# Attention products reordered with 1024 instead of 1152 columns, and an expert mask that spans all 128 rows

**Profiler page.** How to read it: one execution, slowest core, us unless ns; L and a number is a source line. 1 busy time by engine, 2 the same in 40 slices (tenths; PEclk the granted TensorE clock), 3 DMA queues, 4 the chain that set the end, 5 groups by cost and what they waited for, 6 DMA issues and landing times.

```text
span 571.5 us, 11703 instructions
## 1 busy us (share of the span) xinstructions
PE 532.9 (93%) x2527; PEld 366.3 (64%) x2527; DVE 438.1 (77%) x1060; ACT 353.9 (62%) x995; POOL 254.8 (45%) x349
## 2 busy tenths in 40 slices
PE   2999999999999999999999856999999999999996
PEld 1666666767676666666766544666667666666763
DVE  6689998999999989999899978465655555555554
ACT  2446777777777777787777553455555555555543
POOL 4467878788878786878788521000000000000000
PEclk9999999999999999999999958899999999999999
DMA  7700000000000000000000010000101000000001
GB/s 205 206 2 1 27 13 37 37 37 0 37 37 37 0 37 37 37 0 37 37 37 10 29 74 0 1 19 19 37 0 37 18 18 18 18 18 18 18 19 37
DMA packets 24889, 18.65 MB, mean 33 GB/s; under 512 B 2316, under 2 KB 20647, under 8 KB 24871
## 3 DMA queue, kind: packets, MB, share of 16 engines
q1 hardware_dynamic: 24870, 18.44, 10.2%
HBM read 5.85 MB, written 4.19 MB: 18 GB/s over the span
## 4 chain that ended last, share of the span: by engine, by line
PE 52%; POOL 19%; issue 18%; ACT 4%; DVE 3%; POOLq 1%; SPq 1%; DMA 0%; ACTq 0%; DVEq 0%
POOL kv L379 14%; PE ps_c L500 5%; PE ps_q L607 3%; PE ps_i L607 3%; PE ps_a L462 3%; PE ps_s L637 2%; PE ps_c L637 2%; PE ps_t L623 2%; PE ps_a L623 2%; PE ps_t L607 2%; PE ps_q L608 2%; PE ps_a L607 2%; PE ps_q L609 2%; PE ps_t L608 2%; PE ps_s L640 2%
## 5 line engine op out<-in xcount | busy, mean ns | idle before, releaser
L500 PE MATMUL ps_c<-kv,tri 128*128 128x360 f32 (+1 forms) x384 | 142.6, 491 | 0.0
L379 POOL TENSOR_TENSOR kv<-qk,v_aug 128x1152 f32<-128x1152 f32 x64 | 139.4, 2178 | 5.3 <-DVE qk L945 5.3
L954 DVE TENSOR_TENSOR prod<-ps_c,qk 128x360 f32<-128x360 f32 (+1 forms) x192 | 98.7, 541 | 1.0 <-PE ps_c L500 0.9
L1199 DVE TENSOR_TENSOR hid_lo<-hid,hid_hi 128x512 fp32r<-128x512 f32 x78 | 54.0, 693 | 44.6 <-ACT hid_hi L858 43.6
L858 ACT ACTIVATE hid_hi<-hid 128x512 fp32r<-128x512 f32 x80 | 50.4, 630 | 59.1 <-DVE hid L1185 56.2
L1003 DVE TENSOR_REDUCE red<-prod 128x144 f32<-128x1152 f32 x64 | 86.1, 1345 | 0.0
L500 PEld LDWEIGHTS ps_c<-kv,tri 128*128 128x128 f32 x384 | 64.2, 192 | 29.3 <-issue 15.1
L462 PE MATMUL ps_a<-w_qkv,hT 128*128 128x384 f32 x128 | 53.8, 503 | 0.0
L1185 DVE TENSOR_TENSOR hid<-silu_g,ps_i 128x512 f32<-128x512 f32 x40 | 27.5, 687 | 29.5 <-PE ps_i L609 29.4
L735 ACT ACTIVATE xn<-x_all,nmr,rstd 128x128 f32 (+1 forms) x64 | 31.5, 493 | 20.6 <-POOL nmr L365 20.6
L945 DVE SCALAR_TENSOR_TENSOR qk<-e_qk,ps_a 128x256 f32<-128x256 f32 x64 | 26.8, 419 | 22.6 <-ACT e_qk L749 22.5
(11 more groups left out here) (225 smaller groups left out, 1283.1 us busy)
## 6 DMA issues: line engine op xcount, KB each, us to landing
x_all<-in_L_attn_x_dram SPq DMA_DIRECT2D x8, 512.0 KB, 6.8
h_hi<-hi_w SPq DMA_DIRECT2D x16, 256.0 KB, 2.3
h_lo<-lo_w SPq DMA_DIRECT2D x16, 256.0 KB, 2.4
out_dram<-x_all SPq DMA_DIRECT2D x16, 256.0 KB, 2.3
wmod_sb<-in_L_wmod_dram SPq DMA_DIRECT2D x1, 384.0 KB
raw_g<-L_ffn_expert_gate_w_dram SPq DMA_DIRECT2D x1, 256.0 KB
raw_u<-n_L_ffn_expert_up_w_dram SPq DMA_DIRECT2D x1, 256.0 KB
raw_d<-L_ffn_expert_down_w_dram SPq DMA_DIRECT2D x1, 256.0 KB
```

The lines of the kernel that those rows point to most:

```text
L379: nc.gpsimd.tensor_tensor(kv[:, c2 % 2, :].rearrange("p (h m d) -> p h m d", h=HEADS, m=HV), k_b.broadcast_to(shape), v_b.broadcast_to(shape),
L500: mm(ps_c[k][:, 0:(h1 - h0) * w], tri[:], kv[:, c3 % 2, h0 * w:h1 * w], start=True, stop=True).then_inc(s["C_done"], 1)
L954: V.tensor_tensor(prod[:, h0 * w:h1 * w].rearrange("p (h m d) -> p h m d", m=HV, d=HD), ps_c[k][:, 0:heads * w].rearrange("p (h m d) -> p ...
L1199: V.tensor_tensor(hid_lo[:, j % 2, :], hid[:, j % 2, :], hid_hi[:, j % 2, :].bitcast(F32), ALU.subtract).then_inc(s["lo_done"], 1)
```

**Old kernel.**

| what | value |
|---|---|
| median of three runs | 567.82 us |
| the profiled execution | 573.23 us, span 571.5 us |
| granted PE clock, mean over the span | 0.978 |
| busy, share of span | PE 93%, DVE 77%, PEld 64%, ACT 62%, POOL 45% |
| attention, 40 to 200 us (160 us) | PE 156.04, DVE 149.68, POOL 127.22, ACT 119.98 us busy |
| experts, 400 to 560 us (160 us) | PE 160.00, PEld 107.30, DVE 90.39, ACT 86.68, POOL 0 us busy |
| chain that ended last | PE 52%, POOL 19%, issue 18%, ACT 4%, DVE 3% |

**Reference program.**

```python
h = layernorm(x) * (1 + ca) + sa
q, k = elu(h @ Wq + bq) + 1, elu(h @ Wk + bk) + 1; v = h @ Wv + bv    # 16 heads of 8
s[t] = sum over t' <= t of outer(k[t'], v[t'])                        # 8 x 8, per head
z[t] = sum over t' <= t of k[t']
values[t] = (q[t] @ s[t]) / (q[t] . z[t] + 1e-6)                      # per head
x = x + ga * (values @ Wo + bo)
h = layernorm(x) * (1 + cb) + sb
# 8 experts of 64 hidden units, 2 of them chosen per token, and a shared expert of 128
x = x + gb * (sum over e of where(token chose e, mlp_e(h) * wmean[e], 0) + shared_mlp(h))
```

**Change tried.** There are two parts. In the attention part, the products of k and v are laid out in the order m, head, d in place of head, m, d; POOL no longer multiplies the column of ones (1024 columns in place of 1152), and the sums of k come from a fourth matmul of 128 columns that reads k directly. The three banks now hold 384 columns each. PE's third bank also waits until `val` of the chunk before is made, and the rows of `w_o` are permuted by eight loads in place of one. In the expert part, `pick`, `sel_w` and `selT` have 128 rows or columns in place of 8, zero beyond the eighth, so that the mask product and the small transposes use all of the array.

```diff
-THIRDS = [(0, 6), (6, 11), (11, 16)]
+KV8 = HEADS * HD * HD
+BANKW = KVW // 3
...
-        pick = sb("pick", [E, UNITS - 1, 2, I], BF16)
+        pick = sb("pick", [P, UNITS - 1, 2, I], BF16)
...
-        sel_w = sr("sel_w", [P, 2, 4 * E], BF16)
+        sel_w = sb("sel_w", [P, 2, 4, P], BF16)
...
-        v_aug = sa("v_aug", [P, 4, HEADS, HV])
-        kv = sa("kv", [P, 2, KVW])
+        v_aug = sa("v_aug", [P, 4, HV, HEADS])
+        kv = sa("kv", [P, 2, KV8])
...
-        selT = sb("selT", [E, 2, 512], BF16)
+        selT = sb("selT", [P, 2, 512], BF16)
...
-            load(w_o[:], wo, w_loaded)
+            for m in range(HD):
+                load(w_o[m * HEADS:(m + 1) * HEADS, :], wo.rearrange("(h m) n -> m h n", m=HD)[m], w_loaded)
...
-                    k_b = qk[:, c2 % 4, P:2 * P].rearrange("p (h o d) -> p h o d", h=HEADS, o=1)
-                    v_b = v_aug[:, c2 % 4].rearrange("p h (m o) -> p h m o", o=1)
-                    shape = [P, HEADS, HV, HD]
-                    nc.gpsimd.tensor_tensor(kv[:, c2 % 2, :].rearrange("p (h m d) -> p h m d", h=HEADS, m=HV),
+                    k_b = qk[:, c2 % 4, P:2 * P].rearrange("p (o h d) -> p o h d", h=HEADS, o=1)
+                    v_b = v_aug[:, c2 % 4, 0:HD, :].rearrange("p m (h o) -> p m h o", o=1)
+                    shape = [P, HD, HEADS, HD]
+                    nc.gpsimd.tensor_tensor(kv[:, c2 % 2, :].rearrange("p (m h d) -> p m h d", h=HEADS, m=HD),
                                             k_b.broadcast_to(shape), v_b.broadcast_to(shape),
                                             ALU.mult).then_inc(s["kv_done"], 1)
...
-                    for k, (h0, h1) in enumerate(THIRDS):
+                    for k in range(3):
                         wait_count(pe, "qm_done", 3 * n - 2 + k)
-                        w = HD * HV
-                        mm(ps_c[k][:, 0:(h1 - h0) * w], tri[:], kv[:, c3 % 2, h0 * w:h1 * w],
-                           start=True, stop=True).then_inc(s["C_done"], 1)
+                        if k == 2:
+                            wait_count(pe, "norm_done", n - 1)
+                        w = BANKW if k < 2 else KV8 - 2 * BANKW
+                        last = mm(ps_c[k][:, 0:w], tri[:], kv[:, c3 % 2, k * BANKW:k * BANKW + w],
+                                  start=True, stop=True)
+                        if k == 2:
+                            last = mm(ps_c[k][:, w:BANKW], tri[:], qk[:, c3 % 4, P:2 * P], start=True, stop=True)
+                        last.then_inc(s["C_done"], 1)
...
-            pe.wait_ge(w_loaded, 128)
+            pe.wait_ge(w_loaded, 128 + 16 * (HD - 1))
...
-                    last = nc.tensor.transpose(ps_m[:].bitcast(BF16)[0:E, ts(j, P)], sel_w[:, t, ts(j, E)], ident_b[:])
+                    last = nc.tensor.transpose(ps_m[:].bitcast(BF16)[:, ts(j, P)], sel_w[:, t, j, :], ident_b[:])
...
-                    A(v_aug[:, c1 % 4, :, 0:HD], ps_a[:, 2 * P:3 * P].rearrange("p (h m) -> p h m", m=HD),
+                    A(v_aug[:, c1 % 4, 0:HD, :].rearrange("p m h -> p h m"), ps_a[:, 2 * P:3 * P].rearrange("p (h m) -> p h m", m=HD),
...
-                A(selT[:, t, :], ps_m[0:E, 0:256].bitcast(BF16), ACT.Copy).then_inc(s["selT_done"], 1)
+                A(selT[:, t, :], ps_m[:, 0:256].bitcast(BF16), ACT.Copy).then_inc(s["selT_done"], 1)
...
-                        V.tensor_tensor(prod[:, h0 * w:h1 * w].rearrange("p (h m d) -> p h m d", m=HV, d=HD),
-                                        ps_c[k][:, 0:heads * w].rearrange("p (h m d) -> p h m d", m=HV, d=HD),
-                                        qk[:, c3 % 4, h0 * HD:h1 * HD].rearrange("p (h o d) -> p h o d", o=1, d=HD)
-                                        .broadcast_to([P, heads, HV, HD]), ALU.mult).then_inc(s["qm_done"], 1)
+                        V.tensor_tensor(prod[:, cols].rearrange("p (m x) -> p m x", x=P),
+                                        ps_c[k][:, 0:BANKW].rearrange("p (m x) -> p m x", x=P),
+                                        qk[:, c3 % 4, 0:P].rearrange("p (o x) -> p o x", o=1)
+                                        .broadcast_to([P, BANKW // P, P]), ALU.mult).then_inc(s["qm_done"], 1)
```

More of the change, by code:

```diff
@@ L136, in adaln_block @@
         bias_parts = sa("bias_parts", [P, 3 * P], BF16)
-        eps_parts = sa("eps_parts", [P, HEADS, HV], BF16)
+        eps_parts = sa("eps_parts", [P, FV], BF16)
         gabo = sa("gabo", [B, D])
@@ L406, in _ @@
                                          base=0, pattern=[[1, P]], channel_multiplier=-1))
-            hm = head_mask[:].rearrange("p (h m) -> p h m", m=HV)
+            hm = head_mask[:].rearrange("p (m h) -> p h m", m=HV)
             made(nc.gpsimd.memset(head_mask[:], 1.0))
@@ L506, in step @@
                         wait_count(pe, "s_read", 7 * b3 + c3)
-                        mm(ps_s[:, 0:FV], qk[:, c3 % 4, P:2 * P], v_aug[:, c3 % 4].rearrange("p h m -> p (h m)"),
+                        mm(ps_s[:, 0:FV], qk[:, c3 % 4, P:2 * P], v_aug[:, c3 % 4].rearrange("p m h -> p (m h)"),
                            start=(c3 == 0), stop=True, skip_group_check=True).then_inc(s["ktv_done"], 1)
@@ L550, in step @@
                     wait_count(pe, "add_done", n)
-                    last = mm(ps_i[:, 0:FV], ones_b[:], eps_parts[:].rearrange("p h m -> p (h m)"),
+                    last = mm(ps_i[:, 0:FV], ones_b[:], eps_parts[:],
                               start=True, stop=(c3 == 0))
@@ L914, in _ @@
             V.memset(ones_b[:], 1.0)
+            V.memset(sel_w[:], 0.0)
             V.memset(v_aug[:], 1.0)
@@ L950, in times_q @@
                     if valid(n):
-                        h0, h1 = THIRDS[k]
-                        heads, w = h1 - h0, HV * HD
+                        cols = slice(k * BANKW, (k + 1) * BANKW)
                         dve.wait_ge(s["C_done"], 3 * n + k + 1)
-                        V.tensor_tensor(prod[:, h0 * w:h1 * w].rearrange("p (h m d) -> p h m d", m=HV, d=HD),
-                                        ps_c[k][:, 0:heads * w].rearrange("p (h m d) -> p h m d", m=HV, d=HD),
-                                        qk[:, c3 % 4, h0 * HD:h1 * HD].rearrange("p (h o d) -> p h o d", o=1, d=HD)
-                                        .broadcast_to([P, heads, HV, HD]), ALU.mult).then_inc(s["qm_done"], 1)
+                        V.tensor_tensor(prod[:, cols].rearrange("p (m x) -> p m x", x=P),
+                                        ps_c[k][:, 0:BANKW].rearrange("p (m x) -> p m x", x=P),
+                                        qk[:, c3 % 4, 0:P].rearrange("p (o x) -> p o x", o=1)
+                                        .broadcast_to([P, BANKW // P, P]), ALU.mult).then_inc(s["qm_done"], 1)
                 prev_pairs = c % 2 == 1 and (is_reg or b < B)
@@ L973, in step @@
                     mean_var(((c - 1) // 2 + 1) % 2, lo, hi)
-                num = nd[:].rearrange("p (h m) -> p h m", m=HV)
+                num = nd[:].rearrange("p (m h) -> p m h", m=HV)
                 wait_count(dve, "red_done", min(n, NCH) if isinstance(n, int) else n)
@@ L982, in step @@
                     wait_count(dve, "norm_done", v)
-                    V.reciprocal(rec, num[:, :, HD]).then_inc(s["rec_done"], 1)
+                    V.reciprocal(rec, num[:, HD, :]).then_inc(s["rec_done"], 1)
                 times_q(2)
@@ L987, in step @@
                     wait_count(dve, "valT_ps", v - 1)
-                    V.tensor_tensor(val[:, c4 % 2, :].rearrange("p (h m) -> p h m", m=HD), num[:, :, 0:HD],
-                                    rec.rearrange("p (h o) -> p h o", o=1).broadcast_to([P, HEADS, HD]),
+                    V.tensor_tensor(val[:, c4 % 2, :].rearrange("p (m h) -> p m h", m=HD), num[:, 0:HD, :],
+                                    rec.rearrange("p (o h) -> p o h", o=1).broadcast_to([P, HD, HEADS]),
                                     ALU.mult).then_inc(s["norm_done"], 1)
@@ L1037, in _ @@
             V.tensor_tensor(condT[:, 2, :], ps_t[:, 0:B], condT[:, 1, :], ALU.mult).then_inc(s["setup_dve"], 1)
-            dve.wait_ge(w_loaded, 128)
+            dve.wait_ge(w_loaded, 128 + 16 * (HD - 1))
             V.tensor_scalar(bias_row[0:1, 0:2 * P], bias_row[0:1, 0:2 * P], 1.0, None, ALU.add)\
@@ L1053, in _ @@
                     for k, part in enumerate(EPS_PARTS):
-                        last = V.memset(eps_parts[32 * k:32 * k + 1, :, HD:HV], part)
+                        last = V.memset(eps_parts[32 * k:32 * k + 1, HD * HEADS:FV], part)
                     last.then_inc(s["dve_const"], 1)
@@ L1176, in _ @@
                     for q in range(2):
-                        V.tensor_copy(sel_w[:, q, :], sel_m1[:, ts(q, 4 * E)]).then_inc(s["selw_done"], 1)
+                        V.tensor_copy(sel_w[:, q, :, 0:E], sel_m1[:, ts(q, 4 * E)]
+                                      .rearrange("p (j e) -> p j e", e=E)).then_inc(s["selw_done"], 1)
             assert steps[0] == CHOICE_OPS
@@ L1238, in expert_row @@
                         no = b * 2 + 2 + t
```

(4 more changed lines are left out.)

**Forecast.** The prediction took PE alone to bound the expert part, and DVE and PE to be both nearly full in attention. Its sum was 568 - 19 - 2.5 + 2 - 1 = 547.5 us, stated as 547 us, range 538 to 558.

**After the run.** Faster: a run takes 3.2% less time than it did.

The changed kernel took 550.7 us (median of four, 549.52 to 551.54) where the kernel before took 568.42 us: a ratio of 0.9682, 95% interval 0.9651 to 0.9713, so 17.7 us less. The profiled execution took 551.5 us.

What follows compares the result with a forecast made beforehand.

Steps and rivals of the forecast that it cites:

- PE sets the pace of the expert part: Expert part, 400 to 560 us: PE alone sets the pace, busy for all 160 us, DVE and ACT at about 55%.
- The mask product loses 0.30 us, 64 times, 19 us: Expert part: the full-array mask removes 0.30 us of unhidden weight loads around each of 64 mask products, 19 us.
- The small transposes give 2 to 3 us: Sixteen groups of small transposes, which show gaps similar to the mask product's, were put at 2 to 3 us.
- The rival: the gaps come from the change between fp32r and bf16: Gaps come from the type change, not the eight rows, and stay: about 574 us; slower by over 1% had chance 0.06.
- Attention nearly cancels out: POOL's shorter product gives some 5 us, the fourth matmul takes 3 to 6: Attention part: POOL's product falls from 2.18 to about 1.95 us, some 5 us; the fourth matmul's weight loads cost 3 to 6.
- Seven more loads delay the start by up to 2.3 us, of which 2 were counted: Start of the kernel: seven more loads, about 0.33 us of issue each, delay it by up to 2.3 us.

**Why the prediction was right.**

The forecast was 547 us with a range of 538 to 558; 550.7 us was measured. **The main cause of the gain is that the mask product has 128 rows: with 8 rows it opened gaps of 0.28 us in PE's queue, 64 times.** With the full-array mask alone on the kernel before, the time was 547.97 us, 20.3 us less; with the mask product alone put back to 8 rows in the changed kernel it was 567.24 us, 16.5 us more.

- *PE sets the pace of the expert part.* Right: PE was busy for all 155 us from 385 to 540 us of the changed kernel too, and the shorter steps went straight into the time. A pair of tiles went from 26.81 to 24.20 us.
- *The mask product loses 0.30 us, 64 times, 19 us.* Right in kind, slightly too large. By the pitch of 0.24 us that the prediction itself gives, its three steps of 0.99 us exceed it by 0.27 us, 17 us in all, and not by 0.30. With 8 rows the three steps took 0.97 to 0.99 us at every place, with 128 rows 0.69 to 0.71 us. That is 0.28 us a product, 18 us, as is the time over pairs of tiles; the medians give 16.5 us. The prediction read the gaps as weight loads that are not hidden. For the load behind the mask product the trace agrees: with 128 rows it starts while the mask product runs, with 8 rows only 0.31 us later; whether the late load makes the gap or comes of it, the records do not tell. The load of the mask product itself is recorded level with its own product in both kernels, so that half of the reading is not shown by the load records. The Trainium skill, in "TensorEngine Tiling (Array Packing)", section "Tiling Modes", says that a change of the tiling mode drains the engine; if an 8-row product runs in another mode than its 128-row neighbours, there is one change before it and one behind it. The steps up to the mask product and behind it agree with that, 0.33 and 0.32 us in place of 0.23; the next step, 0.33 us too, is one more than two changes account for by themselves, and no record names the mode, so the drain itself is not shown.
- *The small transposes give 2 to 3 us.* Right: with only the product back at 8 rows a pair of tiles took 26.47 us against 26.81 before, 0.17 us for each of 16 groups, 2.7 us. The steps around a group, 0.97 us with 8 columns and 0.76 with 128, would make it 0.21 us, 3.4 us.
- *The rival: the gaps come from the change between fp32r and bf16.* Fell. The mask product is still bf16 between fp32r products, and its gaps are gone.
- *Attention nearly cancels out: POOL's shorter product gives some 5 us, the fourth matmul takes 3 to 6.* The balance was right by luck, since both terms were wrong. The ordinary attention step, one for each chunk, was 4.48 us before and 4.49 after. Halving POOL's product further left it at 4.49 us, and so did halving DVE's sum, where PE was busy for 36.05 of the 36.38 us of eight steps; so POOL's product did not set the ordinary step. What PE streams is the same: three products of 1152 columns before, and now 1024 columns and a fourth of 128; with one transpose among them they hold PE's queue for 2.05 us before and 2.06 after. The fourth matmul therefore replaced columns and added none; it is not a new cost, though leaving it out, and with it these columns, took 5.5 us off. What attention did gain, 298.08 to 296.14 us in the profiled executions, came mostly from one step of eight, 5.60 us before and 5.37 after: 7 x 0.23 = 1.6 us. In that step DVE's small product for the next sequence waits for POOL's product to end: it took 1.74 us before and 1.51 after, and only 0.28 us where it started no later than POOL's product.
- *Seven more loads delay the start by up to 2.3 us, of which 2 were counted.* The term was mis-sized. The prediction priced an issue at 0.33 us; the eight loads of 16 rows took 3.56 us, 0.45 us each, in place of 0.34 us for one, and the whole delay lay on the path. With one load of the same bytes the first product of q, k and v started at 13.78 in place of 17.41 us, and the kernel took 547.24 us, 3.5 us less.

The balance of the medians: 568.4 - 20.3 for the mask + 3.5 for the loads = 551.6 us, and the 550.7 measured leave 0.9 us for the rest of the attention part, less than the 2 to 4 us over which the runs of one kernel spread. The forecast missed by 3.7 us, 1.5 of them by the loads and 1.2 by the mask. What stays open: whether 32, 64 or 96 rows would open the gaps, which was not tried, whether the drain or the late weight load is what makes them, and which engine or chain is the next limit of the attention step, at most 0.1 us below PE.

**What to carry to other kernels.**

In a dense queue of 128-row products, look at the distance between starts around every product that has fewer rows: here an 8-row product cost 0.28 us each time, and padding the operands with zeros to 128 rows cost nothing that the trace shows. When work is moved off an engine, count what the engine that sets the step still streams: here 1152 columns either way, so 0.21 us a chunk taken from POOL bought nothing in the ordinary step. An engine's share of the chain that ended last is weak evidence where two paths are nearly level: POOL's share was 19%, 5% and 19% in three kernels whose ordinary steps took 4.48 to 4.49 us. A change of layout that splits one small load into eight is paid at the queue, and in full if something on the path waits behind it under the same semaphore.

**What the runs showed of the hardware.**

- An elementwise product of DVE with both inputs in SBUF (128 x 128, f32) took 1.74 us while POOL's 1152-column product ran, 1.51 us beside the 1024-column one, 0.62 us beside 512 columns, and 0.28 us when it started level with it. In the first three cases it started about 0.6 us into POOL's product and ended 0.14 to 0.16 us after it, seven times in each kernel. DVE's sum and statistics showed no such stretch (in the changed kernel the sum took 1.33 to 1.35 us and one statistics instruction 0.27 to 0.29 us throughout). The Trainium skill says in "SBUF — State Buffer", section "Who interferes with whom", that a DVE instruction with two SBUF inputs contends with a GpSimd instruction that reads SBUF, and that the port pair they share is an exclusive lock; the trace agrees, with DVE done 0.14 to 0.16 us after POOL's product.
- That wait, not POOL's own pace, was how POOL's length reached the time in the attention part, in seven steps of 64: with half of POOL's product only these steps changed, from 5.37 to 4.49 us.
